# Scan layers written out as one program of sixteen quads, with the preparation of the next quad placed at other turns

## What was changed

The loop over layers and the block for the last one become one block of sixteen quads (`ML * NQ`). The items of `AHEAD` move: the layer norm of a quad starts nine turns before the running quad begins, the projections and the convolution come seven turns or so earlier, and the logarithm, series, pick and add of softplus stand in turns of their own. The output projection and its copy move to turns 11 and 12. `zs` and `u` get three buffers for two, `A` gets two for one, and the exponential for the decays of the next layer becomes an item of turn 14. The small product for `center` becomes four `tensor_scalar` operations. The loads of the next layer's weights are issued within the block.

```diff
-    PROJECT_AT = LAG + 4
-    OUT_AT = LAG + 6
+    PROJECT_AT = LAG + 8
+    OUT_AT = LAG + 9
...
-        zs = s.sb("zs", [P, 2, MC, QT])
-        u = s.sb("u", [P, 2, MC, QT])
+        zs = s.sb("zs", [P, 3, MC, QT])
+        u = s.sb("u", [P, 3, MC, QT])
...
-        A = s.sb("A", [P, MC, DS])
+        A = s.sb("A", [P, 2, MC, DS])
...
-        AHEAD = {0: [("stats", 0), ("rstd", 0), ("convw", 0)], 2: [("center", 0)], 3: [("apply", 0)], 4: [("turn", 0)], 6: [("hT", 0)],
-                 8: [("in", 0)], 9: [("zc", 0)], 10: [("in", 1)], 11: [("zc", 1), ("conv", 0), ("conv", 1)], 12: [("conv", 2), ("conv", 3)],
-                 13: [("conv", 4), ("conv", 5)], 14: [("conv", 6), ("conv", 7)], 15: [("gate", 0)], 17: [("xp", 0)], 18: [("proj", 0)],
-                 19: [("dtp", 0)], 20: [("dtp", 1), ("soft", 0)], 21: [("square", 0)], 22: [("soft", 1)],
-                 23: [("square", 1), ("log", 0), ("series", 0)], 24: [("log", 1), ("pick", 0), ("series", 1)],
-                 25: [("add", 0), ("pick", 1)], 26: [("add", 1), ("dtu", 1)], 30: [("dtu", 0)]}
+        AHEAD = {-9: [("stats", 0), ("rstd", 0)], -5: [("center", 0)], -4: [("apply", 0)], -2: [("turn", 0)],
+                 0: [("convw", 0), ("hT", 0)], 2: [("in", 0), ("in", 1)], 3: [("zc", 0)], 4: [("zc", 1), ("conv", 0), ("conv", 1)],
+                 5: [("conv", 2), ("conv", 3)], 6: [("conv", 4), ("conv", 5)], 7: [("conv", 6), ("conv", 7)], 8: [("gate", 0)],
+                 12: [("xp", 0)], 13: [("proj", 0)], 14: [("decay", 0)], 15: [("dtp", 0)], 16: [("dtp", 1), ("soft", 0)],
+                 17: [("square", 0)], 18: [("soft", 1)], 19: [("square", 1)], 20: [("log", 0), ("series", 0)], 21: [("log", 1)],
+                 22: [("series", 1), ("pick", 0)], 23: [("add", 0)], 24: [("pick", 1)], 25: [("add", 1)], 26: [("dtu", 1)], 30: [("dtu", 0)]}
+        OUT_AFTER = 1 + 2 * MC
...
             elif w == "zc":
-                if j >= 1 and i == 0:
-                    act.wait_ge(q["y_ready"], MC * j)
-                act.copy(zs[:, to, i, :], given(act, taken(j, 2 + i))).then_inc(q["a_used"], 1)
+                if j >= 2 and i == 0:
+                    act.wait_ge(q["y_ready"], MC * (j - 1))
+                act.copy(zs[:, three, i, :], given(act, taken(j, 2 + i))).then_inc(q["a_used"], 1)
...
+            elif w == "decay" and j % NQ == NQ - 1:
+                decay(act, (j + 1) // NQ)
...
-                dve.scalar_tensor_tensor(center[:, :], mv[:, :, 0], -1.0, rstd[:, :], ALU.mult, ALU.mult).then_inc(q["center_ready"], 1)
+                for b in range(QB):
+                    ins = dve.tensor_scalar(center[:, b:b + 1], mv[:, b, 0:1], rstd[:, b:b + 1], -1.0, ALU.mult, ALU.mult)
+                ins.then_inc(q["center_ready"], 1)
...
-        def layer_block(layer, last):
+        def all_layers():
-            ahead = NQ - 1 if last else NQ
-            END = NQ * NK
+            QUADS = ML * NQ
+            ahead = QUADS - 1
+            END = QUADS * NK
             def prepared(g):
-                j = g // NK
-                return [(w, i, j) for w, i in AHEAD.get(g % NK, [])] if j < ahead else []
+                items = []
+                for turn in sorted(AHEAD):
+                    j, late = divmod(g - turn, NK)
+                    if late == 0 and 0 <= j < ahead and not (j == 0 and turn < 0):
+                        items += [(w, i, j) for w, i in AHEAD[turn]]
+                    if g == 0 and turn < 0:
+                        items += [(w, i, 0) for w, i in AHEAD[turn]]
+                return items
...
                     for chunk in range(2, QUADS * NC):
                         f, m = divmod(chunk, NC)
-                        if f == NQ - 1 and m == 3 and not last:
-                            sp.wait_ge(q["a_used"], taken(NQ - 2, RING))
+                        layer, quad = divmod(f, NQ)
+                        if quad == NQ - 1 and m == 1 and layer < ML - 1:
+                            sp.wait_ge(q["a_used"], taken(f - 1, RING))
                             load_ahead(sp, layer + 1)
+                        if quad == 0 and m == 7 and layer:
+                            sp.wait_ge(q["a_used"], projected(f - 1))
+                            load_late(layer)
...
-        with nc.Fori(0, ML - 1) as layer:
-            layer_block(layer, False)
-        layer_block(ML - 1, True)
+        all_layers()
```

More of the change, by code:

```diff
@@ L232, in mamba_phase @@
         tokens = lambda t: t.rearrange("p (b t) -> p b t", b=QB)
-        AHEAD = {0: [("stats", 0), ("rstd", 0), ("convw", 0)], 2: [("center", 0)], 3: [("apply", 0)], 4: [("turn", 0)], 6: [("hT", 0)],
-                 8: [("in", 0)], 9: [("zc", 0)], 10: [("in", 1)], 11: [("zc", 1), ("conv", 0), ("conv", 1)], 12: [("conv", 2), ("conv", 3)],
-                 13: [("conv", 4), ("conv", 5)], 14: [("conv", 6), ("conv", 7)], 15: [("gate", 0)], 17: [("xp", 0)], 18: [("proj", 0)],
-                 19: [("dtp", 0)], 20: [("dtp", 1), ("soft", 0)], 21: [("square", 0)], 22: [("soft", 1)],
-                 23: [("square", 1), ("log", 0), ("series", 0)], 24: [("log", 1), ("pick", 0), ("series", 1)],
-                 25: [("add", 0), ("pick", 1)], 26: [("add", 1), ("dtu", 1)], 30: [("dtu", 0)]}
+        AHEAD = {-9: [("stats", 0), ("rstd", 0)], -5: [("center", 0)], -4: [("apply", 0)], -2: [("turn", 0)],
[5 more added lines that the diff above has]
+        OUT_AFTER = 1 + 2 * MC
         RING = 8
         def taken(j, n):
-            return RING * j + n + (j if n > 1 else max(j - 1, 0))
+            return RING * j + n + (j if n > OUT_AFTER else max(j - 1, 0))
         def ring_bank(n):
@@ L259, in mamba_phase, with ahead_tensor @@
         held = [None]
-        def ahead_tensor(pe, ar, w, i, j, to):
+        def ahead_tensor(pe, ar, w, i, j, to, three):
             if w == "turn":
@@ L282, in ahead_tensor @@
                 for c in range(MC):
-                    ins = pe.matmul(bank[0:XPM], xpw[:, c, :], u[:, to, c, :], start=(c == 0), stop=(c == MC - 1))
+                    ins = pe.matmul(bank[0:XPM], xpw[:, c, :], u[:, three, c, :], start=(c == 0), stop=(c == MC - 1))
                 ins.then_inc(q["a_done"], 1)
@@ L287, in ahead_tensor, with ahead_scalar @@
                 pe.matmul(ar.fill(pe), dtw[0:XPM, i * P:(i + 1) * P], v[:, :], start=True, stop=True).then_inc(q["a_done"], 1)
-        def ahead_scalar(act, w, i, j, to, quad):
+        def ahead_scalar(act, w, i, j, to, three, quad):
             if w == "hT":
@@ L298, in ahead_scalar @@
                 for c in range(MC):
-                    act.activation(zs[:, to, c, :], zs[:, to, c, :], ACT.Silu)
+                    act.activation(zs[:, three, c, :], zs[:, three, c, :], ACT.Silu)
                 for c in range(MC):
-                    act.activation(u[:, to, c, :], given(act, taken(j, 2 + MC + c)), ACT.Silu, bias=cols(M_CB + c, 1)).then_inc(q["a_used"], 1)
+                    act.activation(u[:, three, c, :], given(act, taken(j, 2 + MC + c)), ACT.Silu, bias=cols(M_CB + c, 1)).then_inc(q["a_used"], 1)
                 act.preload_act_table_set("natural_log_exp_and_others")
@@ L329, in ahead_scalar, with ahead_pool @@
                 ins.then_inc(q["xn_ready"], 1)
-        def ahead_pool(pool, w, i, j, to):
+        def ahead_pool(pool, w, i, j, to, three):
             if w == "convw":
-                pool.wait_ge(q["w_loaded"], 32)
+                pool.wait_ge(q["w_loaded"], 32 * max((j + 1) // NQ, 1))
                 by_tap = inw[:, 0:MD].rearrange("p (c e) -> p c e", c=MC).unsqueeze(2)
@@ L340, in ahead_pool, with ahead_vector @@
                 pool.wait_ge(q["a_used"], taken(j, 1 + 2 * MC))
-                pool.tensor_tensor(dtu1[:, to, :], dt[:, to, 1, :], u[:, to, 1, :], ALU.mult).then_inc(q["dtu1_ready"], 1)
-        def ahead_vector(dve, ch, w, i, j, to, quad, first=False):
+                pool.tensor_tensor(dtu1[:, to, :], dt[:, to, 1, :], u[:, three, 1, :], ALU.mult).then_inc(q["dtu1_ready"], 1)
+        def ahead_vector(dve, ch, w, i, j, to, three, quad, first=False):
             tiles = [R[:, quad * QB + b, :] for b in range(QB)]
@@ L368, in ahead_vector, with decay @@
                     dve.wait_ge(q["dbu0_done"], DS * (j + 1))
-                dve.tensor_tensor(ps[:, DTU0_BANK, :], dt[:, to, 0, :], u[:, to, 0, :], ALU.mult).then_inc(q["dtu0_ready"], 1)
+                dve.tensor_tensor(ps[:, DTU0_BANK, :], dt[:, to, 0, :], u[:, three, 0, :], ALU.mult).then_inc(q["dtu0_ready"], 1)
         in_order = [w for turn in sorted(AHEAD) for w in AHEAD[turn]]
[L373 to L377, removed]
+        def decay(act, layer):
+            if layer:
+                act.wait_ge(q["w_loaded"], 32 * layer)
+            count = max(layer, 1)
+            act.activation(A[:, layer % 2, :, :], al, ACT.Exp).then_inc(q["exp_neg"], 1)
+            act.wait_ge(q["exp_neg"], count)
+            act.mul(A[:, layer % 2, :, :], A[:, layer % 2, :, :], -1.0).then_inc(q["A_ready"], 1)
         def load_ahead(sp, layer):
```

(80 more changed lines are left out.)

## The program it belongs to

```python
def _selective_scan(u, dt, Bm, Cm, A, D):
    def step(h, inp):
        ut, dtt, bt, ct = inp
        dA = jnp.exp(dtt[..., None] * A)
        h = dA * h + (dtt * ut)[..., None] * bt[:, None, :]
        y = jnp.einsum('bdn,bn->bd', h, ct)
        return (h, y)
    ...
    return ys.swapaxes(0, 1) + u * D

def _mamba(h, in_w, cw, cb, xp_w, dtp_w, dtp_b, A_log, D, out_w):
    xz = jnp.einsum('bld,ed->ble', h, in_w)
    xin, z = jnp.split(xz, 2, axis=-1)
    xc = jax.nn.silu(_causal_conv(xin, cw, cb))
    dbc = jnp.einsum('bld,ed->ble', xc, xp_w)
    dtr, Bm, Cm = (dbc[..., :DR], dbc[..., DR:DR + DS], dbc[..., DR + DS:])
    dt = jax.nn.softplus(jnp.einsum('blr,dr->bld', dtr, dtp_w) + dtp_b)
    A = -jnp.exp(A_log)
    y = _selective_scan(xc, dt, Bm, Cm, A, D)
    y = y * jax.nn.silu(z)
    return jnp.einsum('bld,ed->ble', y, out_w)

for i in range(NL):
    residual = hidden + residual if residual is not None else hidden
    hidden = _layernorm(residual, norm_w[i], norm_b[i])
    hidden = _mamba(hidden, ...)
```

## Where the time went without the edit

| | |
|---|---|
| median of 3 runs | 3000.7 us (2992.92 to 3004.63) |
| the profiled execution | 3001.13 us, span 2999.3 us |
| GpSimd busy, 60 to 1180 us of the span | 1020.00 of 1120 us |
| VectorE busy, the same stretch | 946.24 us |
| TensorE busy (matmuls), the same stretch | 810.01 us |
| ScalarE busy, the same stretch | 575.99 us |
| 1180 us to the end | 1820 us, parts that the change does not touch |

### One profiled run, no edit

How to read it: one execution, slowest core, us unless ns; L and a number is a source line. 1 busy time by engine, 2 the same in 40 slices (tenths; PEclk the granted TensorE clock), 3 DMA queues, 4 the chain that set the end, 5 groups by cost and what they waited for, 6 DMA issues and landing times. The chain is left out here.

```text
span 2999.3 us, 31220 instructions
## 1 busy us (share of the span) xinstructions
PE 2130.1 (71%) x9713; PEld 1344.4 (45%) x9726; DVE 2021.3 (67%) x3518; ACT 1312.0 (44%) x2070; POOL 1382.6 (46%) x1243
## 2 busy tenths in 40 slices
PE   4777777766777773866777577768979999944552
PEld 1322222222322322764555255557876677633441
DVE  4888788888888896656666466656654445645467
ACT  4555555455555540223444244423434334523663
POOL 3999899989989994004444444410001111110001
PEclk8888887888888887878988788888889999955895
DMA  3334333333433431000000000001000000000000
GB/s 118 127 128 140 116 127 119 120 130 127 140 123 127 127 127 36 21 13 14 1 0 0 24 0 0 0 0 45 0 1 15 1 8 7 1 0 0 1 1 14
DMA packets 43643, 157.44 MB, mean 52 GB/s; under 512 B 3456, under 2 KB 5248, under 8 KB 43008
## 3 DMA queue, kind: packets, MB, share of 16 engines
q1 hardware_dynamic: 43520, 156.07, 15.8%
HBM read 153.96 MB, written 2.10 MB: 52 GB/s over the span
## 5 line engine op out<-in xcount | busy, mean ns | idle before, releaser
L565 PE MATMUL m_ps<-m_hc,ident 128*128 128x512 f32 x1024 | 606.9, 709 | 286.9 <-POOL m_hc L518 253.9
L518 POOL TENSOR_TENSOR m_hc<-m_h,m_rows 128x512 f32<-128x512 f32 x512 | 656.8, 1304 | 49.2 <-DVE m_h L466 49.1
L565 PEld LDWEIGHTS m_ps<-m_hc,ident 128*128 128x128 f32 x1024 | 199.8, 217 | 646.2 <-POOL m_hc L518 484.1
L508 POOL TENSOR_TENSOR m_dBu<-m_dtu,m_rows 128x512 f32<-128x512 f32 x256 | 331.1, 1294 | 32.1 <-issue 23.0
L466 DVE TENSOR_TENSOR_SCAN m_h<-m_ps,m_dBu 128x512 f32<-128x512 f32 x256 | 310.5, 1213 | 42.2 <-ACT m_ps L534 37.9
L466 DVE TENSOR_TENSOR_SCAN m_h<-m_dA,m_ps 128x512 f32<-128x512 f32 x256 | 306.3, 1196 | 1.0
L534 ACT ACTIVATE m_ps<-m_dt,m_A 128x508 f32<-128x508 f32 x256 | 174.9, 683 | 154.1 <-DVE m_h L466 153.6
L534 ACT ACTIVATE m_dA<-m_dt,m_A 128x508 f32<-128x508 f32 x256 | 182.3, 714 | 95.1 <-DVE m_h L466 80.0
L1630 PE MATMUL q_ps<-q_junk,q_bits 128*128 128x256 bf16 x800 | 121.7, 313 | 119.2 <-DVE q_junk L1665 119.2
L459 DVE TENSOR_TENSOR m_ps<-m_ps,m_rows 128x512 f32<-128x512 f32 x256 | 178.2, 696 | 24.7 <-issue 8.3
L1099 POOL TENSOR_TENSOR cross_nullpart<-cross_prob,cross_nv 128x260 f32<-128x260 f32 x64 | 40.3, 629 | 306.8 <-DVE cross_osb L757 175.3
(11 more groups left out here) (342 smaller groups left out, 4811.1 us busy)
## 6 DMA issues: line engine op xcount, KB each, us to landing
m_rows<-m_rows_dram SPq DMA_DIRECT2D x128, 1024.0 KB, 5.3
cross_ctq<-in_ctx SPq DMA_DIRECT2D x8, 512.0 KB, 4.1
f_W<-in_f_w SPq DMA_DIRECT2D x2, 1604.0 KB, 6.3
w_W<-in_c_w SPq DMA_DIRECT2D x1, 3072.0 KB, 9.8
m_taps<-in_mamba_taps SPq DMA_DIRECT2D x4, 512.0 KB, 7.0
m_Wp<-in_mamba_w SPq DMA_DIRECT2D x4, 443.0 KB, 6.3
X<-in_x SPq DMA_DIRECT2D x1, 1024.0 KB, 4.8
m_rows_dram<-m_v SPq DMA_DIRECT2D x16, 64.0 KB, 1.6
```

Source lines behind the costliest of these rows:

```text
L508: pool.tensor_tensor(term_of(g), dtu1[:, f % 2, :], row_of(g, 0), ALU.mult).then_inc(q["dbu1_done"], 1)
L518: pool.tensor_tensor(hc[:, g % 6, :], h[:, g % H_SLOTS, :], row_of(g, 1), ALU.mult).then_inc(q["hc_done"], 1)
L565: pe.matmul(ps[:, g % MC, :], ident[:, :], hc[:, g % 6, :], start=(i < MC), stop=(i >= NK - MC)).then_inc(q["acc_done"], 1)
```

## Timing with the edit

Run time went down by 1.4%.

The changed kernel takes 2959.97 us (median of 4, 2957.61 to 2963.29) against 3002.66 us for the kernel before (median of 4, 2992.92 to 3008.66). The ratio is 0.9862, with a 95% interval of 0.9833 to 0.989, so about 41 us are gained. The profiled execution took 2963.29 us, span 2961.5 us.

A forecast was written before the change was run, and what follows sets the result against it. GpSimd was taken to bound the scan layers; about 32 us from layer barriers and 30 us from stalls inside quads, 62 us off 3000.7, gave 2938 us, within 2905 to 2970.

The forecast's parts named there:

- The second term: Inside the quads: GpSimd loses some 17 us a layer, 66 in all, to stalls and slower products; half counted, about 30 us.
- the first term: At the three boundaries between layers: GpSimd's idle time at the barriers goes in one block, some 32 us gained.
- The rival of the prediction: New gate and logarithm places make ScalarE late more often: 64 us more idle against 32 gained, 3033 us; slower given 0.04.

## Afterwards

### Why the prediction was right, and which of its terms was too large

The prediction was 2938 us within 2905 to 2970; the kernel took 2960 us, in the range and faster, as forecast. It counted two gains on GpSimd, the engine that bounds the scan layers: 32 us from the barriers between layers, and 30 us from waits inside the quads; the code behind the scan layers was to stay as it is. The scan stage, from GpSimd's first product of states and C to its last, got 45.7 us shorter; in the two profiled executions 1.8 us were gained ahead of it and 9.7 us lost behind it, which makes 37.8 us of span, and the medians differ by 42.7 us.

**Main cause, shown: the barriers between the layers are gone.** Before, GpSimd stood still 31.4 us in all at the three boundaries, while the last projection, the residual add and the restart ran. With the sixteen quads in one block and the turns left as they were, the scan stage shrank by 33.9 of the 45.7 us that the whole change takes off it, GpSimd's idle time at the boundaries was gone, and the kernel took 2961.5 us against 3000.9. Nothing was given back in the next quad: GpSimd's waits for scans went from 49.1 to 46.9 us. The smaller parts of the change (third buffers, moved weight loads, the small product in four operations) were in that kernel too and were not tried one by one. This term was right.

**The second term was mis-sized: 30 us forecast, 11.8 us measured.** That is the stage of the changed kernel, 1042.0 us, against 1053.8 us with the turns of the kernel before; in the whole time the two differ by 1.5 us, which is within the noise. The prediction took the whole distance between a layer's 265 us and 248 us of undisturbed work as slack, 66 us over four layers, and counted half. (The 265 us begin with the layer's third product, at 330.71; from its first, at 328.25, to the end of the last, at 596.01, they are 267.8, so the distance was some 20 us a layer.) That the total came out in the range is partly luck: the forecast for the first term was good, and the excess of the second was smaller than the range was wide. Two things were wrong in the second term.

First, only part of it was waiting. The kernel before waited 49.1 us for scans; the rest was products that ran longer than one does alone. That part hardly moved: the products with C (hc) took 656.8 us in both kernels, the input terms (dBu) 331.1 and then 326.9. The small `rstd` operation of the layer norm grew from 230 to 646 ns, 6.2 us in all. Its new place is beside an add of VectorE with two operands in SBUF (that of dt, 361.94 to 364.32 in one quad, with rstd from 363.70 to 364.41); in the one quad where it began after that add, at 756.51, it took 0.22 us.

Second, of the waiting, two stalls went and a new one came. Both old ones can be seen on VectorE before the change. These lines are from its timeline at the start of a quad, where it waits for rstd, and near its end, where the item that picks the branch of softplus waits for the logarithm:

```profile
399.23 1.22 DVE L350 SCALAR_TENSOR_TENSOR m_center<-m_mv,m_rstd 128x4 f32<-128x4 f32 x1 [2.79 <-POOL m_rstd L114]
...
443.69 0.74 DVE L358 COPY_PREDICATED m_dt<-m_small,m_ps 128x512 f32<-128x512 uint32 x1 [2.81 <-ACT m_dt L324]
```

GpSimd's waits behind the two, from its timeline in the same layer:

```profile
405.88 1.27 POOL L518 TENSOR_TENSOR m_hc<-m_h,m_rows 128x512 f32<-128x512 f32 x1 [1.78 <-DVE m_h L466]
446.96 1.64 POOL L518 TENSOR_TENSOR m_hc<-m_h,m_rows 128x512 f32<-128x512 f32 x1 [1.26 <-DVE m_h L466]
449.28 1.63 POOL L518 TENSOR_TENSOR m_hc<-m_h,m_rows 128x512 f32<-128x512 f32 x1 [0.69 <-DVE m_h L466]
```

The new turns take the layer norm out of the turns where VectorE also makes the output of the quad before, and they give the logarithm turns of its own before the pick. VectorE's waits for the logarithm, 42.1 us, are gone, those for rstd fell from 31.5 to 3.1 us, and so are GpSimd's waits at these places. The prediction had said that the stalls come where ScalarE, held up by the gate or the logarithm, is late with a decay. Before the change the gate did make VectorE wait for a decay, 2.4 us in this quad, but no wait of GpSimd came of it; and behind the logarithm it was VectorE's own pick that waited, not a decay.

**What took the rest back, shown: one wait in each quad, behind the gate or behind the residual add, and either of the two is enough to cause it.** The gate's item moved to turn 8 and the residual add to turn 14, and ScalarE makes its decays up to four turns ahead of VectorE, so the late decays and the add come within a few turns. This is VectorE in the changed kernel, in a quad whose gate held it up for 4.50 us (the first line), and in one where the add did (the last two):

```profile
338.48 1.22 DVE L480 TENSOR_TENSOR_SCAN m_h<-m_ps,m_dBu 128x512 f32<-128x512 f32 x1 [4.50 <-ACT m_ps L551]
```

```profile
273.84 5.15 DVE L503 TENSOR_TENSOR R<-R,m_o 128x512 f32<-128x512 f32 x1
278.92 1.21 DVE L480 TENSOR_TENSOR_SCAN m_h<-m_dA,m_ps 128x512 f32<-128x512 f32 x1
```

GpSimd beside them, once with the wait behind the gate, once with the wait behind the add:

```profile
339.79 2.50 POOL L533 TENSOR_TENSOR m_hc<-m_h,m_rows 128x512 f32<-128x512 f32 x2 [1.45 <-DVE m_h L480]
```

```profile
277.15 1.30 POOL L533 TENSOR_TENSOR m_hc<-m_h,m_rows 128x512 f32<-128x512 f32 x1
280.20 1.27 POOL L533 TENSOR_TENSOR m_hc<-m_h,m_rows 128x512 f32<-128x512 f32 x1 [1.76 <-DVE m_h L480]
```

One such wait in each quad makes 24.6 of the 31.4 us that are left: 1.4 to 1.5 us behind the gate in six quads, 1.76 us behind the add in nine. The rest is two waits at the start and one behind the add of dt. With the gate two turns later the idle time stayed at 30.5 us; with the add moved to TensorE it fell to 16.9 us; with both it was 4.2 us and the kernel took 2933.9 us. So there was more than the 30 us of the second term to be had inside the quads: both edits together shorten the stage by another 31.2 us, on top of the 11.8. But most of it did not come with any of the placings that were run; the add had to leave VectorE as well. The slow add was there before the change. In the last quad of the kernel before, which has no preparation beside it and so no wait for rstd or for the logarithm, it took 6.97 us, and GpSimd waited behind it. VectorE's line, then GpSimd's two:

```profile
1097.50 6.97 DVE L488 TENSOR_TENSOR R<-R,m_o 128x512 f32<-128x512 f32 x1
```

```profile
1102.66 1.27 POOL L508 TENSOR_TENSOR m_dBu<-m_dtu,m_rows 128x512 f32<-128x512 f32 x1
1106.29 2.49 POOL L518 TENSOR_TENSOR m_hc<-m_h,m_rows 128x512 f32<-128x512 f32 x2 [2.36 <-DVE m_h L466]
```

**The rival of the prediction**, that ScalarE would be late more often and the kernel end at 3033 us, happened in part. VectorE's waits for a decay grew from 37.9 to 56.7 us, but GpSimd's idle time, which that rival had doubling, fell. GpSimd works behind VectorE and has products in hand, and a wait of VectorE of 2 to 3 us is taken up by them: with the residual add on TensorE, no gate stall of 2.8 us made GpSimd wait, while seven of the ten of 4.5 us did, for 1.5 us each.

**Left open.** In the profiled executions the code behind the scan layers took 9.7 us more after the change than before. It is the same code, and it took 1852.8 to 1869.7 us over six kernels, one execution each; in the local attention layers, 654.2 to 664.6 us, TensorE's busy time went along, 474.9 to 484.7 us. The mean granted clock of TensorE there was 0.85 in the shortest, 0.84 in the longest and 0.83 in the next to it, which settles nothing. No cause in the change was found or tried, so it stays open whether the new turns' 11.8 us reach the whole time.

### To carry to other kernels

An engine that fills 90% of a stage pays for every barrier in it with its full idle time, and taking the barriers away gave that back here (31.4 us of idle time, 33.9 us of stage), since the work that ran in the gap could go beside its products. Inside the stage count only the waits of that engine, by place, and ask how long each stall of the engine that feeds it is against the work that it has in hand: a stall of 2.8 us was free, one of 4.5 us mostly cost 1.5 us. Where two stalls can each cause the same wait, taking away one shows little; try both together before calling either harmless.

### What the runs showed of the hardware

The residual add on VectorE reads two tiles of 128x512 floats from SBUF. With GpSimd idle it took 0.69 us; beside a GpSimd that worked on products without a gap it took up to 6.97 us, in the kernel before. Its ends follow GpSimd's: begun at 273.84 in the changed kernel, it ended at 278.99, 0.54 us after GpSimd's last product in hand had ended at 278.45; the one of 6.97 us, begun at 1097.50, ended 0.54 us after a product that had ended at 1103.93. It does not always wait so long: begun at 407.66 it took 1.46 us, beside a GpSimd that was busy too. The other way about, GpSimd's pair of products at 408.54 took 3.07 us for the usual 2.49 while the add finished in it. Here is that VectorE line, then GpSimd's two, from the changed kernel:

```profile
407.66 1.46 DVE L503 TENSOR_TENSOR R<-R,m_o 128x512 f32<-128x512 f32 x1
```

```profile
407.32 1.26 POOL L523 TENSOR_TENSOR m_dBu<-m_dtu,m_rows 128x512 f32<-128x512 f32 x1
408.54 3.07 POOL L533 TENSOR_TENSOR m_hc<-m_h,m_rows 128x512 f32<-128x512 f32 x2
```

The other two operations of VectorE with both inputs in SBUF, the add of dt and the product of dt and u, grew with the new turns (the product's own turn did not move): means of 921 and 855 ns before, 1636 and 1579 ns after, and still about as short as before (912 and 853 ns) in one block with the old turns. Their groups in the changed kernel, with the input term, which reads one tile from SBUF and one from PSUM and kept its 0.7 us (696 ns before):

```profile
L367 DVE TENSOR_TENSOR m_dt<-m_dt,m_rl 128x512 f32<-128x512 f32 x30 | 49.1, 1636 | 0.1
L374 DVE TENSOR_TENSOR m_ps<-m_dt,m_u 128x512 f32<-128x512 f32 x15 | 23.7, 1579 | 0.0
L473 DVE TENSOR_TENSOR m_ps<-m_ps,m_rows 128x512 f32<-128x512 f32 x255 | 178.3, 699 | 15.6 <-DVE m_h L480 0.5
```

The Trainium skill, page "SBUF — State Buffer", section "Who interferes with whom", states that a VectorE instruction with two SBUF inputs contends with a GpSimd instruction that reads SBUF, and that one with at most one SBUF input, outside the two-port modes, does not. The traces agree in both points: 0.69 against up to 6.97 us for the one kind, at most 0.70 us throughout for the other.

The same page of the Trainium skill, section "Summary: rules for kernel authors", says that of the two the second one to issue fully blocks until the first finishes. Read so, the add should have waited for one product; here the measurement decides, and the add that took 5.15 us ended only after four products in a row. What decides who comes next was not tried, nor was the same add with one operand from PSUM.
